# Gated cross-attention and feed-forward on one core: SyncE's transfers and three VectorE operations in another order

## The edit

On SyncE, the load of x for batch i+3 now comes ahead of the spreading of the reciprocals; the load of the context stands behind that and ahead of the low keys; the eight transfers of the high keys go from the middle of the step to its end, behind the gathering of the sums (`denominators`) and the store. On VectorE, the inversion of the sums goes from the beginning of step i+3 for a batch i to the end of step i+2, ahead of `keys_low`; the keeping of the residual's maximum comes ahead of the wait for the output product; the bias of the values comes ahead of the residual instead of after the fourth row maximum; the statistics of the residual come after the first row maximum instead of the fifth.

```diff
@@ SyncE's step @@
                 if exists(i, -3):
                     reciprocals_saved(i - 3, other)
                     odd_heads_moved(other, halved(r, turn, -3))
-                if exists(i, -3):
-                    reciprocals_spread(i - 3, other, halved(r, turn, -3))
-                if exists(i, 0):
-                    keys_low_spread(i, halved(r, turn, 0), r // 2, par, par)
-                if exists(i, 1) and r % 2 == 1:
-                    keys_high_spread(halved(r, turn, 1), ((r + 1) // 2) % 2)
                 if exists(i, -1) and exists(i, 3):
                     sp.wait_ge(xres_ready, i)
                     load_x(i + 3, slot(r, 3))
+                if exists(i, -3):
+                    reciprocals_spread(i - 3, other, halved(r, turn, -3))
                 if r % 2 == 0 and exists(i, 4):
                     sp.wait_ge(ct_lo, halved(r, turn, 2) + 1)
                     load_ctx(i + 4)
+                if exists(i, 0):
+                    keys_low_spread(i, halved(r, turn, 0), r // 2, par, par)
                 if exists(i, -2):
                     denominators(i - 2, par)
                 if exists(i, -4):
                     store(i - 4, r)
+                if exists(i, 1) and r % 2 == 1:
+                    keys_high_spread(halved(r, turn, 1), ((r + 1) // 2) % 2)
@@ VectorE's step @@
                 if exists(i, 2):
                     statistics(i + 2, slot(r, 2), turned(r, turn, 2), par)
                     dve.wait_ge(ln1_bn_t, QT * i + 3 * QT)
-                if exists(i, -3):
-                    reciprocal_sums(i - 3, 1 - par, halved(r, turn, -3))
+                if exists(i, -5):
+                    top_kept(i - 5, slot(r, -1))
                 if exists(i, 2):
                     aggregate(i + 2, par)
                 if exists(i, -4):
                     dve.wait_ge(xres_ready, i - 3)
                     dve.wait_ge(op_done, i - 3)
-                if exists(i, -5):
-                    top_kept(i - 5, slot(r, -1))
+                if exists(i, 1):
+                    values_biased(i + 1, slot(r, 1))
                 if exists(i, -4):
                     residual(i - 4, r)
@@
                 for u in range(UNITS):
                     if exists(i, 0):
                         maxima(i, par, u)
+                    if u == 0 and exists(i, -4):
+                        residual_statistics(i - 4, r)
                     if u in (1, 2) and exists(i, 1):
                         queries_low(i + 1, slot(r, 1), u - 1)
-                    if u == 3 and exists(i, 1):
-                        values_biased(i + 1, slot(r, 1))
                     if u == 3 and exists(i, 2):
                         inputs_low(i + 2)
-                    if u == 4 and exists(i, -4):
-                        residual_statistics(i - 4, r)
+                if exists(i, -2):
+                    reciprocal_sums(i - 2, par, halved(r, turn, -2))
                 if exists(i, 2) and r % 2 == 0:
                     keys_low(halved(r, turn, 2), ((r + 2) // 2) % 2, halved(r, turn, 0))
```

## The computation

```python
def _L0_xattn_ref(Q, K, V, Wq, bq, Wk, bk, Wv, bv, Wo, bo):
    q = _split_heads(Q @ Wq + bq)
    k = _split_heads(K @ Wk + bk)
    v = _split_heads(V @ Wv + bv)
    scores = jnp.einsum('bhqd,bhkd->bhqk', q, k) * scale
    P = jax.nn.softmax(scores, axis=-1)
    O = jnp.einsum('bhqk,bhkd->bhqd', P, v)
    ...
    return O @ Wo + bo

def _L0_ffn_ref(x, w1, b1, w2, b2):
    ...
    h = jax.nn.relu(quant_linear(x, w1, b1))
    return quant_linear(h, w2, b2)

x = x + jnp.tanh(g_xattn[0]) * _L0_xattn_ref(_layernorm(x, axis=-1), ctx_1024, ctx_1024, ...)
x = x + jnp.tanh(g_ffn[0]) * _L0_ffn_ref(_layernorm(x, axis=-1), ...)
```

## Where the time went without the edit

| | |
|---|---|
| time, median of 3 (lowest to highest) | 1436.81 us (1432.56 to 1441.68) |
| profiled execution, its own time | 1434.97 us |
| its span | 1433.2 us |
| busy: PE, DVE, ACT, POOL | 1264.0 (88%), 1086.3 (76%), 1050.8 (73%), 655.7 (46%) |
| PE busy from 400 to 900 us (attention stage) | 459.11 of 500 us, granted clock 0.99 |
| DVE, ACT, POOL busy in the same stretch | 376.67, 396.25, 228.83 us |

### One profiled run, no edit

The page is one execution under the profiler, slowest core; times in us unless marked ns, Lnnn a source line. Parts: engine busy times, 40 slices in busy tenths (PEclk is TensorE's granted clock), DMA queues, the critical chain, the costliest instruction groups (busy, mean ns, idle before and its releaser), DMA issues.

```text
span 1433.2 us, 31437 instructions
## 1 busy us (share of the span) xinstructions
PE 1264.0 (88%) x9640; PEld 947.9 (66%) x9640; DVE 1086.3 (76%) x2203; ACT 1050.8 (73%) x1742; POOL 655.7 (46%) x724
## 2 busy tenths in 40 slices
PE   3889989999999998999989999897298888999998
PEld 2667777777777777777777777775244444666665
DVE  2777767777787776777767777685299998888887
ACT  4678777788777877778777788775366664777785
POOL 6234444444444444444444444433498861333332
PEclk9899999999999999999999999998599999999999
DMA  3222333323333233332333323332243320445444
GB/s 105 72 74 88 97 104 93 104 85 96 104 93 105 86 99 100 93 105 85 96 100 93 109 85 97 104 112 76 80 134 114 102 88 14 154 141 162 144 149 147
DMA packets 155145, 146.60 MB, mean 102 GB/s; under 512 B 41952, under 2 KB 142560, under 8 KB 155104
## 3 DMA queue, kind: packets, MB, share of 16 engines
q1 hardware_dynamic: 155104, 146.08, 33.4%
HBM read 78.39 MB, written 34.60 MB: 79 GB/s over the span
## 4 chain that ended last, share of the span: by engine, by line
PE 32%; issue 23%; DVE 15%; POOL 12%; DMA 7%; SPq 6%; ACT 3%; DVEq 1%; POOLq 0%; ACTq 0%
PE psum L907 11%; PE psum L936 7%; DVE acc_max L1134 5%; SPq L313 4%; DVE m_neg L1023 3%; PE psum L722 2%; PE psum L843 2%; POOL o_f L469 2%; DVE q_pair L995 2%; POOL o_lo L473 2%; DMA x_dram<-xres 2%; DMA x_t<-in_x 2%; PE psum L828 2%; PE psum L724 2%; PE psum L723 2%
## 5 line engine op out<-in xcount | busy, mean ns | idle before, releaser
L1023 DVE TENSOR_REDUCE m_neg<-psum 128x4 f32<-128x480 f32 x512 | 326.0, 651 | 60.3 <-PE psum L801 52.1
L595 ACT ACTIVATE probs<-psum 120x512 f32<-120x512 f32 x512 | 294.4, 591 | 96.8 <-PE psum L829 86.3
L828 PE MATMUL psum<-q_pair,kh_hi 128*120 128x256 f32 x1024 | 284.6, 299 | 2.3 <-ACT probs L595 1.1
L907 PE MATMUL psum<-xqT,w1q 128*128 (+1 forms) x1024 | 255.0, 383 | 22.2 <-DVE acc_max L1134 16.8
L829 PE MATMUL psum<-q_max,kh_lo 80*120 80x256 f32 x1024 | 270.9, 286 | 0.0
L801 PE MATMUL psum<-kh_hi,q_pair 128*128 128x480 f32 x512 | 209.6, 410 | 24.6 <-DVE m_neg L1023 20.0
L828 PEld LDWEIGHTS psum<-q_pair,kh_hi 128*120 128x120 f32 x1024 | 190.8, 186 | 43.8 <-issue 26.1
L710 ACT ACTIVATE h_i<-psum,hid_bias,hid_scale 128x512 int16<-128x512 f32 x256 | 178.2, 778 | 55.4 <-PE psum L907 45.6
L469 POOL TENSOR_TENSOR o_f<-od,r_rows 128x512 f32<-128x512 f32 x64 | 82.1, 1283 | 262.2 <-DMA r_rows<-r_dram 189.1
L829 PEld LDWEIGHTS psum<-q_max,kh_lo 80*120 80x120 f32 x1024 | 190.2, 186 | 9.7
L907 PEld LDWEIGHTS psum<-xqT,w1q 128*128 128x128 bf16 x1024 | 92.0, 98 | 130.4 <-DVE acc_max L1134 29.0
(11 more groups left out here) (149 smaller groups left out, 2693.0 us busy)
## 6 DMA issues: line engine op xcount, KB each, us to landing
x_t<-x_dram SPq DMA_DIRECT2D x64, 512.0 KB, 4.1
x_t<-in_x SPq DMA_DIRECT2D x64, 256.0 KB, 2.7
r_rows<-r_dram SPq DMA_DIRECT2D x128, 128.0 KB
x_dram<-xres SPq DMA_DIRECT2D x64, 256.0 KB, 2.2
out<-y_t SPq DMA_DIRECT2D x32, 512.0 KB, 3.2
kh_hi<-k_hi_n SPq DMA_DIRECT2D x256, 60.0 KB, 2.2
od<-od SPq DMA_DIRECT2D x64, 128.0 KB, 2.0
ctx_t<-in_ctx SPq DMA_DIRECT2D x32, 240.0 KB, 3.1
```

Source lines behind the costliest of these rows:

```text
L595: act.activation(probs[0:KEYS, c, hl:hl + 2], bank[B_ST[p % 2]][0:KEYS].rearrange("k (e s) -> k e s", e=2), ACT.Exp, scale=SCALE).then_inc ...
L828: pe.matmul(dst, kh_hi[:, r // 2, h, j, r % 2, c], q_pair[:, r, c, h], start=True, stop=False)
L907: last = pe.matmul(bank[banks + i], w1q[:, c, f * P:(f + 1) * P], xqT[:, c, bass.ds(g * GROUP, GROUP)], start=(c == 0), stop=(c == CH - 1))
L1023: dve.tensor_reduce(m_neg[:, par, t, h:h + 4], bank[B_S[u % 2]][:, 0:HH * KEYS].rearrange("p (h k) -> p h k", h=HH), AX.X, ALU.max, negate ...
```

## Measured

The edit cost 0.74% of the run time.

The changed kernel takes 1447.29 us (median of 5 runs, 1444.67 to 1448.67) against 1435.83 us for the kernel before on the same chip (5 runs). The ratio is 1.0074, with a 95% interval of 1.0047 to 1.0101: slower by 11 us, where 1420 us were forecast. Its profiled execution has a span of 1446.6 us.

What follows compares the result with a forecast made beforehand. TensorE was taken as nearly continuous in the attention stage, its one long wait, for o_lo, coming every second step. 1437 - 29 + 19 - 5 gave about 1422, leaned to 1420 us, range 1398 to 1438.

Steps and rivals of the forecast that it cites:

- 29 from an earlier output product in every second step: TensorE, attention stage: earlier reciprocals bring ctxT_hi and the output product 0.9 us earlier once per pair, 32 x 0.9 = 29 us.
- 5 from fewer slow-clock stretches: Attention stage: some slow-clock stretches behind the long waits may go, worth some 5 us.
- 19 us of loss from work placed ahead of VectorE's row maxima: VectorE: statistics moved ahead make the fourth maximum later, 0.3 us net lost in a step, 64 x 0.3 = 19 us.
- 0.3 us a step: TensorE's sixth score unit: net loss per step, from 0.7 us less 0.2 us saved, as part hides.
- the 0.74 us of statistics: VectorE: the residual's statistics, 0.74 us, move from after the fifth to after the first maximum.
- 0.2 us saved: VectorE: keeping the top before the wait for the output product takes 0.2 us off the fourth maximum's delay.
- part of their time would be covered: VectorE: part of the statistics' added time hides, leaving 0.3 us net lost in a step.
- its sample: The output product at 541.29: TensorE waits 2.27 us for o_lo, and its sixth score unit 0.15 us for the fourth maximum.
- the output product hides this wait: VectorE: its wait for x is hidden, as it then waits for the output product anyway.
- The rival that the forecast named: VectorE's statistics delay maxima by their whole 0.74 us in most steps, o_lo wait stays: 1460 us; chance of slower 0.11.

## Afterwards

### Why the prediction was wrong

The forecast was 1420 us: 34 us of gain (29 from an earlier output product in every second step, 5 from fewer slow-clock stretches) less 19 us of loss from work placed ahead of VectorE's row maxima. The kernel became 11 us slower instead. The main cause of that, shown by the runs: two pieces of VectorE's work, the statistics of the residual and the bias of the values, now lie between the output product and the fourth row maximum, and TensorE's sixth score unit (the sixth of a step's eight score products for the maxima, L801) waits for that maximum in every step, 0.74 us where the listed wait was 0 to 0.74 before. Placed there in the kernel before, and nothing else changed, these two alone make it slower, with a ratio of 1.0108 (1.0066 to 1.0149). And they take back more than the rest of the change gives: with both at their old places again (and the copy that keeps the residual's maximum at its own), the change has a ratio of 0.9932, against 1.0074 with them.

- **The gain was there, from one instruction alone, and its size was right in part by luck.** With only the inversion of the sums moved to the end of the step, the kernel before becomes 2.35% faster (ratio 0.9765), which is 34 us, and the pair of steps falls from 30.00 to 28.90 us. The inversion no longer stands behind the wait for x, the reciprocals arrive earlier, and ScalarE no longer waits for o_f ahead of its last exponentials. In the changed kernel that wait fell from 47.4 to 16.3 us in an 800 us stretch. But the forecast had 29 us for an output product that comes 0.9 us earlier once a pair. The part of the step that ends with this wait (the step without keys, behind its sixth score unit) fell by 0.39 us, 12 us in 32 pairs, and by 0.53 us in the changed kernel. The other 0.71 us a pair came in the steps with keys (15.23 to 14.52 us): some 9 us from the end of slow-clock stretches (last section), and the rest from the end of a wait that the forecast did not have (third part below).
- **The loss was mis-sized: 19 us forecast, some 44 us measured.** The changed kernel's ratio of 1.0074 against the 0.9765 of the inversion alone makes 3.1%, 44 us; the pairs, 30.25 against 28.90 us, make 43, and the times themselves, taken on two chips, 39. From the inversion alone to the whole change, the sixth score unit goes from 7.44 to 8.28 us behind the output product in the steps with keys and from 7.41 to 8.20 in the others, and only 0.14 us of it comes back later in each step. The forecast had allowed 0.3 us a step. None of this is a wait for keys: the first score unit of the changed kernel starts 1.97 to 2.01 us behind the output product in every step.
- **First part of the error: the bias of the values was given no price.** The forecast treated only the 0.74 us of statistics. In the code the bias stands behind the wait for the output product, so it does not fill that wait but follows it: in the changed kernel, behind an output product from 503.70, it starts at 505.56 and the residual at 505.90. Put ahead of the wait, it brings the sixth unit 0.25 us earlier in each step (with the copy that keeps the residual's maximum, L1052, going the other way), and the ratio falls from 1.0074 to 0.9898. Moving that copy ahead of the wait was counted as 0.2 us saved and saves less in the steps without keys: it starts at 527.80 and the residual behind it at 527.88 in the kernel before. The Trainium skill's page "PSUM — Partial Sum Buffer", section "Engine vs sequencer instructions", says that VectorE's queue is a strict first-in first-out; the order in the changed kernel's trace agrees, as the bias, whose input was ready earlier, started only after the wait ahead of it.
- **Second part: hardly anything hides the statistics.** The forecast took it that part of their time would be covered, without a reason, and the kernel before had hardly any slack for it: in the step without keys that the forecast had taken as its sample, the fourth maximum runs from 532.64 to 533.30 us and the sixth unit starts at 533.36, and in the other steps without keys the unit follows that maximum as closely, 7.40 to 7.42 us behind the output product, though most of them list no wait. In the changed kernel the unit waits 0.73 to 0.75 us in every step between 400 and 760 us, and VectorE runs without a gap from 505.56 to 513.7. With the statistics alone put back behind the fifth maximum, the sixth unit of the steps without keys came 0.66 us earlier (8.20 to 7.54), and the ratio fell to 0.9852.
- **Third part: one pair of steps was read as if it stood for all.** In the sampled pair the unit waited 0.22 us in the step with keys and 0.15 in the other. In six of the ten other steps with keys between 400 and 760 us it already waits 0.5 to 0.74 us, so the maxima were a limit before the change. The kernel before at 571.73, where an output product starts; SyncE's and GpSimd's rows first, VectorE's next, the sixth score unit, 8.06 us behind the output product, last:

```profile
570.93 0.40 SPq L289 DMA_DIRECT2D x_dram<-xres  x1
...
573.23 1.29 POOL L439 TENSOR_TENSOR xres<-x_t,bo_b 128x512 f32<-128x512 f32 x1 [1.55 <-DMA x_dram<-xres]
```

```profile
571.98 0.75 DVE L978 BATCH_NORM_STATS2 ln_bn<-x_t 128x6 f32<-128x256 f32 x2 [3.21 <-DMA x_t<-in_x]
572.89 0.54 DVE L1037 RECIPROCAL rden_c<-den_c 64x64 f32<-64x64 f32 x1 [0.15 <-DVE ln_bn L978]
573.36 0.18 DVE L983 BATCH_NORM_AGGREGATE ln_mv<-ln_bn 128x2 f32<-128x6 f32 x2
573.74 0.80 DVE L1052 COPY ln_max<-x_max 128x2 f32 x1 [0.20 <-issue]
574.46 0.41 DVE L1041 CUSTOM_DVE_ANT_0 xres<-psum,xres 128x256 f32<-128x256 f32 x1
```

```profile
579.79 0.48 PE L801 MATMUL psum<-kh_hi,q_pair 128*128 128x480 f32 x1 [0.74 <-DVE m_neg L1023]
```

  VectorE waits 3.21 us for x here, but that the output product hides this wait was right as far as VectorE's own list goes: the copy of the kept maximum starts 2.01 us behind the output product's start, and with the inversion alone moved it starts 1.87 to 2.01 us behind it. What the forecast did not see is that the copy takes 0.80 us instead of 0.17, beside GpSimd's addition for xres, so that the residual comes after 2.73 us instead of 1.97 (526.55 and 528.52 with the inversion alone moved). In the eight steps with keys that have no slow start, the copy takes 0.26 to 0.85 us and the sixth unit waits 0.22 to 0.74 us, little where the copy is short and much where it is long. GpSimd's addition is late because it waits for a store that SyncE issued only 0.80 us ahead of the output product, behind transfers that had waited for the inverted sums; with the inversion alone moved that store goes 3.3 us ahead, the addition is done before the copy starts, the copy takes no more than 0.18 us between 400 and 900 us, and the wait for the maxima is all but gone (2.6 us in an 800 us stretch, where it was 11.6). No run moved the copy alone, so this link is read from the traces and not tested by itself.
- **SyncE's new order gave nothing by itself.** The early x was expected to be of no use to TensorE, which is right once the inversion no longer stands behind it. But the order has a price of its own. The eight transfers of the high keys now follow the store, and the store waits for the statistics. With the inversion and the new order, and the statistics in their old place, the first score unit of the step with keys waits for kh_hi, 15.3 us in 26 waits, and the ratio is 0.9932 where it is 0.9765 without the new order. So the early statistics repair what the new order breaks, at the price of the maxima. With the keys put ahead of the store, and the statistics in their old place, both costs are all but gone and the ratio is 0.9761.
- **The rival that the forecast named**, the statistics delaying the maxima by their whole length in most steps, was the right one in kind. It also had TensorE's wait for o_lo right, which stays: 39.1 us before, 36.3 after, in 800 us. Its 1460 us was too much because that wait moves forward with the earlier reciprocals: the rest of a step behind the sixth unit fell from 7.36 to 6.83 us in the step without keys.

What stays open: how the costs would split on one chip. The kernel before took 1435.83, 1447.01 and 1442.01 us in the three sessions, and was traced only in the first. Its granted clock, averaged over a run, was 0.971 in that trace's run and 0.963 to 0.968 in the second session, where its variants had 0.971 to 0.979. So slow-clock stretches of the kernel before may be part of those ratios, such as the 9 us by which moving the bias ahead of the wait gained more by the ratio than by the steps; no trace of it was taken there.

### What to carry to other kernels

Before moving work on an in-order engine, mark for each consumer which instruction it waits for, and sum all that the move puts ahead of that instruction, pieces that stand behind the same wait included. A consumer that starts right at the end of what it needs has no slack of its own, even where no wait is listed. Take the waits from a dozen periods of the trace, not from one: here the sampled pair had 0.22 and 0.15 us where others had 0.74. And when a change bundles several moves of which one repairs the side effect of another, price each alone: one moved inversion was worth 34 us, and its companions cost 44.

### What the runs showed of the hardware

A copy of two columns on VectorE took 0.80 us at 573.74 in the kernel before, where its median is 0.17 us. GpSimd's addition of x_t and bo_b, which started at 573.23, ended at 574.52, within 0.02 us of the copy. In all eight steps with keys between 400 and 760 us that have no slow start, the copy began after such an addition had begun and ended within 0.04 us of its end. In the same eight steps the copy took 0.26 to 0.85 us. The Trainium skill's page "SBUF — State Buffer", section "Who interferes with whom", says that a copy on VectorE in a two-port mode and a GpSimd instruction exclude each other for a whole instruction, the later one waiting; this trace agrees, with 0.6 us added to the copy, the later of the two. With the inversion alone moved, where the addition ended before the copy began, the copy's longest time from 400 to 900 us is 0.18 us. No run tested this by itself.

TensorE's granted clock fell behind the longest waits of the kernel before. Columns of the windows: us, busy of PE, PEld, DVE, ACT and POOL, granted clock, DMA share, GB/s.

```profile
511.30:514.30 3.00, 2.94 (x22) 2.75 (x22) 2.32 (x11) 1.42 (x4) 1.92 (x5) 1.00 0.17 52
541.20:544.20 3.00, 2.90 (x15) 2.91 (x16) 1.09 (x7) 0.51 (x2) 2.27 (x5) 0.58 0.14 45
```

After 1.53 us of idle time, at 511.36, the clock stayed at its full level (2.4 GHz). After 2.27 us, at 541.29, it was near its half level (1.2 GHz), and the first score unit came 3.27 us behind the output product instead of 2.0. The longest such wait in the changed kernel is 1.41 us, and none of the steps looked at had a slow start. In the kernel before, three of eleven steps with keys had one and took 16.0 us against 14.6 to 15.1 for the rest. At about 1 us each that is 9 us in 32 pairs, where the forecast had put 5; this part of the gain did come.
